# Second edge loop of a graph-attention block: the destination row copied to PSUM and the source row added there, both on VectorE

## What was changed

In the second loop the sum now goes to PSUM (`z2_ps`, the first 768 columns of banks 6 and 7). Up to tile 66 VectorE copies the destination row there and then adds the source row in place; from tile 67 on one add reads both rows from SBUF and writes PSUM. The attention row stays in SBUF, where before it was scaled into PSUM. The total adds column 768 of both rings, since the sum no longer covers it. The order is changed too: a tile's sum, weighing, projection step and total now follow each other in the same turn of the loop, where before the weighing and the total belonged to the tile before.

```diff
-        att_ps = ps[:, 6:8, :].rearrange("p a b -> p (a b)")[:, 1024 - D:1024]
+        z2_ps = ps[:, 6:8, :].rearrange("p a b -> p (a b)")[:, 0:D]
...
-                dve.tensor_scalar((rows[:, 2, :], att_ps)[l], rows[:, 2, :], 0.8, None, ALU.mult).then_inc(att_scaled, 1)
+                dve.tensor_scalar(rows[:, 2, :], rows[:, 2, :], 0.8, None, ALU.mult).then_inc(att_scaled, 1)
...
-            def edge_sum(l, t):
-
-                j = t % G
-                dve.tensor_tensor(ring_s[:, j, 0:WL[l]], ring_s[:, j, 0:WL[l]], ring_d[:, j, 0:WL[l]], ALU.add).then_inc(z_ready[l], 1)
...
+                def summed(t):
+
+                    j = t % G
+                    if t >= 1:
+                        dve.wait_ge(mul_ready[1], t)
+                    if t < PROJ_FROM:
+                        dve.tensor_copy(z2_ps, ring_d[:, j, 0:D]).then_inc(z2_moved, 1)
+                        dve.wait_ge(z2_moved, t + 1)
+                        dve.tensor_tensor(z2_ps, z2_ps, ring_s[:, j, 0:D], ALU.add).then_inc(z_ready[1], 1)
+                    else:
+                        dve.tensor_tensor(z2_ps, ring_s[:, j, 0:D], ring_d[:, j, 0:D], ALU.add).then_inc(z_ready[1], 1)
+
                 def weigh(t):
                     dve.wait_ge(z_ready[1], t + 1)
                     j = t % G
-                    dve.scalar_tensor_tensor(out=ring_d[:, j, 0:D], in0=ring_s[:, j, 0:D], scalar=0.0, in1=att_ps,
+                    dve.scalar_tensor_tensor(out=ring_d[:, j, 0:D], in0=z2_ps, scalar=0.0, in1=rows[:, 2, :],
                                              op0=ALU.max, op1=ALU.mult, accum_out=head_sum[:, t % 2, 0:1]).then_inc(mul_ready[1], 1)
 
                 def total(t):
                     dve.wait_ge(mul_ready[1], t + 1)
-                    dve.tensor_tensor(logits[:, t, 0:1], head_sum[:, t % 2, 0:1], ring_s[:, t % G, D:D + 1], ALU.add).then_inc(edge_done[1], 1)
+                    dve.scalar_tensor_tensor(out=logits[:, t, 0:1], in0=head_sum[:, t % 2, 0:1], scalar=ring_s[:, t % G, D:D + 1],
+                                             in1=ring_d[:, t % G, D:D + 1], op0=ALU.add, op1=ALU.add).then_inc(edge_done[1], 1)
...
                 for t in range(ET):
                     landed_rows(1, t)
-                    if t >= 1:
-                        weigh(t - 1)
-                    edge_sum(1, t)
-                    if t >= 1:
-                        total(t - 1)
+                    summed(t)
+                    weigh(t)
                     if t >= PROJ_FROM:
                         project(t - PROJ_FROM)
-                weigh(ET - 1)
-                total(ET - 1)
+                    total(t)
```

More of the change, by code:

```diff
@@ L252, in build @@
         z_ready, mul_ready = [sem(f"z_ready{l}") for l in range(2)], [sem(f"mul_ready{l}") for l in range(2)]
-        z_moved = sem("z_moved")
+        z_moved, z2_moved = sem("z_moved"), sem("z2_moved")
         edge_done = [sem(f"edge_done{l}") for l in range(2)]
```

## What the kernel has to compute

```python
# N, E = 625 nodes, 10625 edges (loops included); DIM = 768
fs = (x @ Ws + bs).reshape(-1, H, D)              # second layer: H = 1, D = 768
fd = (x @ Wd + bd).reshape(-1, H, D)
e = jax.nn.leaky_relu(fs[src] + fd[dst], 0.2)
logits = jnp.einsum('ehd,hd->eh', e, attn)        # then softmax over the edges of a node
```

```python
q_p, k_p = relu_features(q, proj_mat), relu_features(k, proj_mat)
kv = jnp.einsum('blhm,blhd->bhmd', k_p, v)
out = (q_p @ kv) / den                            # 12 heads, then out @ proj_w.T + proj_b
```

## Where the time went without the edit

| what | value |
|---|---|
| time, median of 3 runs | 1366.78 us (1365.81 to 1372.26) |
| the profiled execution | 1363.64 us, span 1361.6 us |
| busy in the span | TensorE 77%, VectorE 69%, ScalarE 45%, GpSimd 42% |
| chain that ended last | PE 37%, POOL 29%, issue 12%, DVE 10%, DMA 8% |
| second loop's first and last sum (L1045) | 628.4 and 959.1 us |
| scaling of the attention row from SBUF into PSUM (L1036), 128x768 | 0.96 us |
| sum (L1045), weighing (L1099), total (L1104), mean | 0.958, 0.953 and 0.15 us |

### Profiler output for the unedited kernel

The page is one execution under the profiler, slowest core; times in us unless marked ns, Lnnn a source line. Parts: engine busy times, 40 slices in busy tenths (PEclk is TensorE's granted clock), DMA queues, the critical chain, the costliest instruction groups (busy, mean ns, idle before and its releaser), DMA issues.

```text
span 1361.6 us, 16327 instructions
## 1 busy us (share of the span) xinstructions
PE 1045.2 (77%) x5539; PEld 866.3 (64%) x5539; DVE 937.9 (69%) x1818; ACT 606.1 (45%) x820; POOL 577.1 (42%) x581
## 2 busy tenths in 40 slices
PE   5975555455551787998999999919897998999981
PEld 4973333333331777996787877707656997888871
DVE  6539888888884898544454554474457656999993
ACT  4106555555553898100434344410145125777770
POOL 1026777777771000014777777776100001333330
PEclk9998777877776788997799999957996899999996
DMA  9956777777776650357777677868303027999986
GB/s 327 377 178 190 209 211 206 209 209 209 205 210 154 170 141 1 104 155 225 229 234 240 203 228 204 270 182 224 118 1 126 7 100 315 400 399 405 403 332 192
DMA packets 84843, 289.48 MB, mean 213 GB/s; under 512 B 15970, under 2 KB 37768, under 8 KB 84149
## 3 DMA queue, kind: packets, MB, share of 16 engines
q0 software_dynamic: 34464, 143.72, 34.7%
q1 hardware_dynamic: 46822, 130.71, 28.3%
q10 hardware_dynamic: 3488, 14.16, 2.6%
HBM read 256.92 MB, written 31.62 MB: 212 GB/s over the span
## 4 chain that ended last, share of the span: by engine, by line
PE 37%; POOL 29%; issue 12%; DVE 10%; DMA 8%; ACT 3%; SPq 0%; DVEq 0%; POOLq 0%; ACTq 0%
POOL ring_s L583 10%; PE ps L1506 10%; PE ps L1507 10%; PE ps L1508 10%; POOL dense_logits L595 10%; POOL ring_d L589 9%; DMA ring_d<-table_dst,dst_i 4%; PE ps L1603 3%; PE ps L1587 1%; PE ps L1537 1%; DMA dl_b<-dense_logits 1%; DMA y_in<-y_rows 1%; DMA dl_a<-dense_logits 1%; ACT de L752 1%; PE ps L1760 1%
## 5 line engine op out<-in xcount | busy, mean ns | idle before, releaser
L583 POOL DMA_INDIRECT ring_s<-table_src,src_i x168 | 172.8, 1028 | 322.9 <-DVE fd_stage L971 256.2
L1566 PE MATMUL ps<-hot_s,hot_d 128*125 128x512 f16 (+1 forms) x840 | 174.9, 371 | 146.6 <-ACT hot_d L714 139.4
L1566 PEld LDWEIGHTS ps<-hot_s,hot_d 128*125 128x125 f16 x840 | 112.0, 173 | 209.7 <-DVE hot_s L1052 153.3
L589 POOL DMA_INDIRECT ring_d<-table_dst,dst_i x168 | 162.3, 966 | 76.6 <-issue 50.6
L595 POOL DMA_INDIRECT dense_logits<-logits,cell_i x168 | 170.3, 1013 | 56.1 <-issue 50.3
L1099 DVE SCALAR_TENSOR_TENSOR ring_d<-ring_s,ps 128x768 f32<-128x768 f32 x84 | 80.1, 953 | 142.1 <-DMA ring_d<-table_dst,dst_i 141.8
L723 ACT COPY ps<-ring_d 128x480 f32<-128x480 f32 x84 | 47.3, 563 | 176.5 <-DMA ring_d<-table_dst,dst_i 166.2
L1506 PE MATMUL ps<-wp,at 128*125 128x384 f32 x300 | 106.6, 355 | 11.4 <-issue 4.4
L623 POOL COPY gather_i<-lst 128x1 int32 (+1 forms) x16 | 7.4, 463 | 234.4 <-DVE lst L1426 142.7
L1507 PE MATMUL ps<-wp,at 128*125 128x384 f32 x300 | 104.3, 348 | 0.0
L1508 PE MATMUL ps<-wp,at 128*125 128x384 f32 x300 | 104.2, 347 | 0.0
(11 more groups left out here) (257 smaller groups left out, 2563.7 us busy)
## 6 DMA issues: line engine op xcount, KB each, us to landing
eraw<-in_moe_w_dram SPq DMA_DIRECT2D x50, 768.0 KB, 6.7
raw<-in_moe_w_dram SPq DMA_DIRECT2D x44, 768.0 KB, 7.3
dense_logits<-neg ACTq DMA_DIRECT2D x1, 12288.0 KB, 41.1
mix_w<-in_qkv_wT_dram SPq DMA_DIRECT2D x18, 384.0 KB, 6.0
dl_a<-dense_logits SPq DMA_DIRECT2D x2, 2187.5 KB
dl_b<-dense_logits SPq DMA_DIRECT2D x2, 2187.5 KB
y_in<-y_rows SPq DMA_DIRECT2D x5, 672.0 KB
ring_s<-table_src,src_i POOLq DMA_INDIRECT x168, 4.3
```

What stands on the lines that cost most here:

```text
L583: pool.indirect_dma_start(out=ring_s[p, j, 0:WL[l]], out_offset=None, in_=table_src[l], in_offset=bass.IndirectOffsetOnAxis(ap=src_i[p, t: ...
L589: pool.indirect_dma_start(out=ring_d[p, j, 0:WL[l]], out_offset=None, in_=table_dst[l], in_offset=bass.IndirectOffsetOnAxis(ap=dst_i[p, t: ...
L1566: last = pe.matmul(ps[0:P, b, o:o + s1 - s0], hot_d[:, j, c * P:(c + 1) * P], hot_s[:, j, s0:s1], start=start and (n <= 5 or n == 9), stop ...
```

## Measured

Change in run time: -0.74%.

The changed kernel takes 1356.14 us (median of 12 runs, 1353.86 to 1362.52) against 1366.3 us before (12 runs, 1360.05 to 1376.76). The ratio is 0.9926, with a 95% interval from 0.9906 to 0.9946: 7 to 13 us less, about 10 by the medians. Forecast were 1360.3 us and a range from 1356 to 1367, so the measured time lies at the lower end of the range.

A forecast was written before the change was run, and what follows sets the result against it. The prediction took GpSimd's descriptor calls to pace the second edge loop, with the mixer gating the first projection step. Gains of 3.5 + 3 = 6.5 us went with a forecast of 1360.3 us, range 1356 to 1367.

The forecast's parts named there:

- The copy was put at 0.96 us: Second edge loop, VectorE: copying a row into PSUM should cost about 0.96 us and read only one SBUF row.
- A tile was to take VectorE about 3.4 us: Second edge loop: copy, add, weighing and total together take VectorE about 3.4 us a tile, under GpSimd's 3.8.
- The rival: Second edge loop: VectorE sets the pace at 4.1 us a tile, time about 1378 us; chance of any slower end 0.07.
- GpSimd should gain most of the 11.7 us by tile 67: Second edge loop: the two-operand add's delay of descriptor calls, about 11.7 us over 65 tiles, mostly goes by tile 67.
- Little of it can be kept: First projection step: it waits for the mixer, freeing about 3 us, plus perhaps half a microsecond from an earlier mixer start.
- should shrink from 35.8 to about 33 us: First projection step to the transposes: gathers lie ready, VectorE no longer waits, so 35.8 us becomes about 33.
- 3.5 + 3 = 6.5 us: Total forecast gain: 3.5 us up to the first projection step plus 3 us from there to the transposes.

## Afterwards

### Why the prediction was right, and where its sum was wrong

The main cause of the 10 us is the one it named. GpSimd's three descriptor calls for each tile set the pace of the second edge loop, and a VectorE add with both operands in SBUF delays a call that starts while it runs. Before, 43 calls between 640 and 875 us started during such an add and together lost 9.2 us; after, no call there is delayed. With the copy to PSUM and the add of one SBUF row the calls average 970, 977 and 944 ns instead of 1058, 1014 and 974, and the first projection step (the first piece of the mixer's output projection, at tile 67) comes 249.2 us into the loop instead of 259.1. With one add of two SBUF rows in the place of copy and add at every tile, and nothing else altered, the kernel took 1369.99 us, 0.43% slower than the kernel before. With the copy and the add kept, but weighing and total moved back into the turn of the next tile, as they stood before the change, it still took 0.57% less than the kernel before, so the new order is not the cause. The Trainium skill, "SBUF — State Buffer", section "Who interferes with whom", says that a DVE instruction with two SBUF inputs contends with a GpSimd instruction that reads SBUF, and one with at most one SBUF input, outside the two-port modes, does not. The traces agree: 1.18 us on average for calls that start under the two-operand add of the kernel before, 0.97 under the copy.

Point by point:

- The copy was put at 0.96 us from the scaling of a row into PSUM; it took 0.958 and delayed no call. Right.
- A tile was to take VectorE about 3.4 us, below GpSimd's 3.8. It took 3.12 us (634.51 to 637.63, copy to copy), and GpSimd's three calls with 0.30 us of issue each 3.79. The rival, a VectorE that sets the pace at 4.1 us, did not come.
- "GpSimd should gain most of the 11.7 us by tile 67": the first projection step came 9.9 us earlier. Right.
- "Little of it can be kept" is the step that failed. The first projection step was to wait for the mixer, which would free only 3.5 us. But the mixer's end is not fixed to the time it had before. In the trace before, TensorE idled 2.87 us ahead of the mixer's second part and was granted 0.50, the 1.2 GHz level, from 640 to 660 us; after the change it idled 2.35 us and was granted 1.00, the 2.4 GHz level, from 640 us on. The mixer then ended 12.9 us earlier in the loop and 6 us ahead of the first projection step, and all of the 9.9 us arrived there. Nor did a gate of 3 us matter: with the mixer started one logit later VectorE waited 3.24 us for it and the kernel took 1356.76 us against 1356.14. A longer gate was not tried.
- The stretch from the first projection step to the last transposes "should shrink from 35.8 to about 33 us", as gathers would lie ready behind the gate. This failed too: it grew to 38.7 us. Measured to the start of the fourth subtraction for those transposes, it grew from 34.7 to 37.6 us. There was no gate; VectorE waited for rows here, and GpSimd's calls were delayed by the adds of two SBUF rows, back from tile 67 on, and by the projection's own such instructions. With the gate, in the kernel whose mixer starts one logit later, it shrank to 33.05, by 1.7 of the 2.8 us forecast; with the old order of the steps, where the step came 2.9 us later without a gate, it took 34.0.

The two errors hang together and cancelled: 3.5 + 3 = 6.5 us was the sum, 9.9 - 2.9 = 7.0 us the trace, so the sum came near by a path that the kernel did not take. Counted from the loop's first VectorE instruction, the fourth subtraction begins at 286 to 287 us in the changed kernel, in that with the old order and in that with the later mixer. The count of gathers fits a pace set by GpSimd up to there: in all three, and in the kernel before at its 293.8 us, GpSimd had by then issued the destination rows of 77 tiles. The delayed calls in the last stretch, timeline of the changed kernel from 888 to 905 us:

```profile
891.99 2.55 DVE L960 TENSOR_TENSOR wp<-wraw,wp 128x2304 fp32r<-128x2304 f32 x1
892.19 3.20 POOL L595 DMA_INDIRECT dense_logits<-logits,cell_i  x1 [0.30 <-issue]
...
897.18 2.55 DVE L960 TENSOR_TENSOR wp<-wraw,wp 128x2304 fp32r<-128x2304 f32 x1
897.40 3.15 POOL L589 DMA_INDIRECT ring_d<-table_dst,dst_i  x1 [0.30 <-issue]
...
903.53 0.97 DVE L1101 TENSOR_TENSOR ps<-ring_s,ring_d 128x768 f32<-128x768 f32 x1 [3.67 <-DMA ring_d<-table_dst,dst_i]
```

Two subtractions of 2,304 columns hold one call each for 2.2 us, and then VectorE waits 3.67 us for the rows. The kernel before had two such delays as well, of 1.3 us each, as the calls started later in the subtraction; the changed one lost more in the other calls too: per tile the three calls took 1565 + 1285 + 1119 = 3969 ns in this stretch against 1106 + 1038 + 1314 = 3458 before.

What stays open: the medians differ by 10.2 us, 3.7 more than the sum, and the two profiled loops by 7.0. The traces don't say whether the rest is chance or lies elsewhere. Also open is why TensorE's clock stayed at the lower level from 640 to 660 us after the pause of 2.87 us and was at the higher one from 640 us on after 2.35 us.

### What to carry to other kernels

Where GpSimd issues the DMAs that pace a loop, look for VectorE instructions with two SBUF operands that run while its calls start, and move one operand through PSUM: 64 us more of VectorE work bought about 10 us, because VectorE was waiting anyway. Where it has no slack this buys less: with the copy at the last 17 tiles as well, among the projection steps, VectorE was busy for 35.8 of 36.4 us and set the pace itself. When a gate seems to eat a gain, ask what the engines ahead of the gate do meanwhile: with the mixer started later GpSimd went on gathering, and VectorE's wait of 3.24 us was paid back by the fourth subtraction. Compare stretches that start at the same instruction, not spans, when the rest of the kernel scatters by more than the effect.

### What was not expected of the hardware

- A delayed call behaves as if it waited for the whole rest of the add and then ran nearly its usual length: with one add of two SBUF rows at every tile, a call ended 0.84 us after the add (706.72 to 707.56), which is also the median of the 48 such calls; in the changed kernel one ended 0.85 us after a subtraction of 2,304 columns (894.54 to 895.39). A call that had started 0.15 us before the add was not touched, and the add beside it kept its 0.97 us; the 46 such calls took 0.95 us on average. So the cost depends on where the add falls against the calls' starts: a two-operand add that began when the rows landed, instead of 0.9 us later behind the weighing, went with a scatter mean of 1177 instead of 1014 ns and a kernel 0.4% slower than before.
- TensorE's granted clock at the start of the mixer's second part differed with the pause ahead of it: after 0.54 and 1.48 us idle (the one add at every tile, the copy at every tile) it was granted 1.00 from 630 to 640 us; after 2.35 us 0.83 there and 1.00 from 640 on; after 2.87 us, before the change, 0.50 from 640 to 660. After 3.85 us (the old order) it was 0.69 from 640 to 650 and 0.83 from 650 to 660, after 4.82 us (the mixer started later) 0.50 and 0.84, so the lower level did not last longer for the longer pauses.
